# Low-weight passes over 64 rows, f16 row maxima and new engine orders in a cross-attention and FFN kernel

## What was changed

- Of `xc`, slot 2 held the context's high part over its rest. A slot 3 is added, with the rest over the high part. The pass with the weights' high part goes over 128 rows of slot 3. The pass with the weights' rest goes over 64 rows, the context's high part alone, half of the units in rows 0 to 63 and half in rows 64 to 127, each into another PSUM bank; the product of the two rests is left out. A letter `h` or `f` of the place says which kind of pass comes first.
- The row maxima are written as f16 and transposed as f16, with an f16 identity.
- The loads of the gate and down weights are issued by ScalarE's queue, those of the up weights by SyncE's; the ones of `km` slots 0 and 1 are written by ScalarE at its third step.
- All five lists are new; the longest lag is 6 and was 7. VectorE has the new function `head_total`, for an item that is in none of the lists.

```diff
-SETUP_AT = (1, 24)
-SCALE_WEIGHTS_AT = (3, 0)
+SETUP_AT = (1, 15)
+SCALE_WEIGHTS_AT = (2, 0)
...
 PE_ORDER = orders("""
-    xt@7/n7 mt:b@5/n6 mx:1a@4/w10 gu:0@7/w3 gu:1@7/n0 s:2b@5/w1 av:0b@6/w2 av:1b@6/w1 mx:1b@4/w20 s:1b@5/w3
-    s:0b@5/w1 s:3b@5/w3 mx:0a@4/w01 down@7/n4 mx:0b@4/w03 yt@6/n5 av:1a@5/w1 mt:a@4/n4 g:b@4/w3 s:1a@4/w2
-    s:0a@4/w1 av:0a@5/w0 k:a@3/w2 g:a@3/w1 s:3a@4/w3 s:2a@4/w0 k:b@3/w2
+    av:1a@4/w0 mt:a@3/n6 av:0b@4/w2 k:b@2/f0 s:3a@3/w3 s:2a@3/w1 mx:1b@2/w32 k:a@2/h0 av:0a@4/w1 g:a@3/h2
+    s:1a@3/w3 s:3b@3/w1 s:1b@3/w0 mx:0a@2/w32 s:0b@3/w1 av:1b@4/w0 g:b@2/h1 mx:0b@2/w32 down@6/n1 s:2b@3/w3
+    xt@5/n5 s:0a@3/w0 mx:1a@2/w13 mt:b@2/n4 gu:1@5/n5 yt@4/n1 gu:0@5/w1
 """)
 ACT_ORDER = orders("""
-    exp:1a@5 exp:0a@5 p_hi:2b@6 xn2@7 k_hi:a@4 g_hi:a@4 exp:3a@5 exp:2a@5 xt_hi@7 max_row:b@5 k_hi:b@4 p_hi:2a@5
-    p_hi:1a@5 p_hi:3a@5 tanh:0@7 tanh:1@7 x_hi@3 exp:2b@5 h_hi:1@7 h_hi:0@7 exp:1b@5 exp:0b@5 p_hi:0a@5 exp:3b@5
-    p_hi:1b@5 p_hi:3b@5 c_hi@2 p_hi:0b@5 xn@2 max_row:a@4 g_hi:b@4
+    exp:3b@4 exp:1b@4 exp:0b@4 p_hi:0b@4 p_hi:1b@4 p_hi:1a@4 g_hi:b@3 xn2@6 exp:2b@4 xt_hi@6 exp:0a@4 p_hi:3b@4
+    tanh:1@6 max_row:b@3 c_hi@1 p_hi:0a@4 h_hi:1@6 tanh:0@6 xn@1 max_row:a@3 x_hi@1 p_hi:2b@4 h_hi:0@6 k_hi:b@2
+    exp:3a@3 exp:2a@3 p_hi:3a@3 k_hi:a@2 p_hi:2a@3 g_hi:a@3 exp:1a@3
 """)
 DVE_ORDER = orders("""
-    g_lo:b@5 nmr2@7 rsum:0a@6 norm:0a@6 stats@1 k_lo:a@4 g_lo:a@4 mean@1 xt_lo@7 max:2a@4 max:3a@4 k_lo:b@4
-    gate:0@7 nmr@2 gate:1@7 up:1@7 up:0@7 rsum:0b@6 h_lo:1@7 norm:0b@6 h_lo:0@7 eps@1 rsum:1b@6 norm:1b@6 max:3b@4
-    max:2b@4 max:0a@4 max:1a@4 finish@7 max:1b@4 x2@6 stats2@6 rsum:1a@5 mean2@6 norm:1a@5 eps2@6 max:0b@4
+    norm:0a@5 k_lo:a@3 g_lo:a@4 max:1a@3 max:0a@3 nmr2@6 rsum:1b@5 norm:1b@5 stats@0 max:0b@3 max:1b@3 finish@7
+    g_lo:b@3 xt_lo@6 nmr@1 max:2a@3 x2@5 gate:1@6 up:1@6 max:3a@3 stats2@5 h_lo:1@6 gate:0@6 rsum:1a@4 mean@0
+    norm:1a@4 up:0@6 rsum:0b@4 norm:0b@4 mean2@5 h_lo:0@6 eps2@5 eps@0 k_lo:b@2 max:3b@2 max:2b@2 rsum:0a@4
 """)
 POOL_ORDER = orders("""
-    x_lo@4 p_lo:1a@6 p_lo:0a@6 rstd2@7 p_lo:3b@6 p_lo:1b@6 p_lo:0b@6 c_lo@3 rstd@2 p_lo:2b@6 p_lo:3a@5 p_lo:2a@5
-    sum:0a@6 sum:1a@6 sum:2a@6 sum:0b@6 sum:1b@6 sum:2b@6
+    c_lo@2 p_lo:2a@4 rstd@1 p_lo:0b@4 sum:0b@5 sum:1b@5 sum:2b@5 x_lo@2 p_lo:1b@4 p_lo:3b@4 p_lo:1a@4 p_lo:0a@4
+    p_lo:2b@4 rstd2@5 p_lo:3a@3 sum:0a@4 sum:1a@4 sum:2a@4
 """)
 SP_ORDER = orders("""
-    move_lo:b@4 load_pair@6 move_hi:a@4 store@7 move@3 load_x@0 load_c@1 move_lo:a@3 move_hi:b@3
+    load_c@1 move_hi:a@4 move_lo:a@4 move@3 move_hi:b@3 load_pair@4 move_lo:b@3 load_x@0 store@7
 """)
 
...
+        ident16 = sb("ident16", [P, P], F16)
...
-        xc = sb("xc", [P, 4, 3, N], F16)
+        xc = sb("xc", [P, 4, 4, N], F16)
...
-        nmax = sb("nmax", [P, 2, IT, H])
+        nmax = sb("nmax", [P, 2, IT, H], F16)
...
-                    sp.dma_start(xc[D:P, slot, 1:3, :], own[:, 1:4:2, :]).then_inc(mv_x[slot], 16)
+                    sp.dma_start(xc[0:D, slot], own).then_inc(mv_x[slot], 16)
+                    sp.dma_start(xc[D:P, slot, 1:4:2, :], own[:, 1:3, :]).then_inc(mv_x[slot], 16)
 
...
-                for j in range(H // 2):
-                    o = dst[:, j * N:(j + 1) * N]
-                    mm(o, a_hi[:, j * P:(j + 1) * P], xc[:, slot, 2, :], start=True, stop=False)
-                    last = mm(o, a_lo[:, j * P:(j + 1) * P], xc[:, slot, 2, :], start=False, stop=True)
-                last.then_inc(done["k"], 1)
+                def halves(opens):
+
+                    for j in (0, 2, 1, 3):
+                        odd = j // 2
+                        rows = slice(odd * D, (odd + 1) * D)
+                        last = mm(dst[:, j * N:(j + 1) * N], a_lo[rows, j * P:(j + 1) * P], xc[rows, slot, 2 + odd, :],
+                                  start=opens and j % 2 == 0, stop=not opens and j % 2 == 1)
+                    return last
+
+                def whole(opens):
+                    for j in range(H // 2):
+                        last = mm(dst[:, j * N:(j + 1) * N], a_hi[:, j * P:(j + 1) * P], xc[:, slot, 3, :],
+                                  start=opens and j % 2 == 0, stop=not opens and j % 2 == 1)
+                    return last
+
+                first_pass, last_pass = (halves, whole) if where[0] == "h" else (whole, halves)
+                first_pass(True)
+                last_pass(False).then_inc(done["k"], 1)
             def values(e, k, where):
                 slot, dst = e.off % 4, duo[int(where[1])]
                 pe.wait_ge(mv_x[slot], e.landed(4, X_MOVES))
-                for jt in range(IT):
-                    o, c_t = dst[:, jt * HC:(jt + 1) * HC], xc[:, slot, 2, jt * P:(jt + 1) * P]
-                    mm(o, c_t, b_hi[:], start=True, stop=False)
-                    last = mm(o, c_t, b_lo[:], start=False, stop=True)
-                last.then_inc(done["g"], 1)
+
+                def halves(opens):
+                    for jt in range(IT):
+                        rows = slice(jt * D, (jt + 1) * D)
+                        last = mm(dst[:, jt * HC:(jt + 1) * HC], xc[rows, slot, 2 + jt, jt * P:(jt + 1) * P], b_lo[rows, :],
+                                  start=opens, stop=not opens)
+                    return last
+
+                def whole(opens):
+                    for jt in range(IT):
+                        last = mm(dst[:, jt * HC:(jt + 1) * HC], xc[:, slot, 3, jt * P:(jt + 1) * P], b_hi[:], start=opens,
+                                  stop=not opens)
+                    return last
+
+                first_pass, last_pass = (halves, whole) if where[0] == "h" else (whole, halves)
+                first_pass(True)
+                last_pass(False).then_inc(done["g"], 1)
             def max_rows(e, k, where):
-                dst = bank(int(where[1]))
+                dst = bank(int(where[1]))[:, 0:N // 2].bitcast(F16)
                 pe.wait_ge(done["max"], count("max", e, final("max", e, range(4))))
                 for it in range(IT):
-                    last = nc.tensor.transpose(dst[0:H, it * P:(it + 1) * P], nmax[:, e.off % 2, it, :], ident[:])
...
-            act.wait_ge(const_done, 1)
-            head_ones(0)
-            head_ones(1).then_inc(ones_done, 1)
+            load_gate_or_up(act, 0)
+            down = down_w.rearrange("(k p) i -> p k i", p=P)
+            act.dma_start(down_raw[:, :, 0:INTER], down).then_inc(ld_f, 16)
+            act.dma_start(down_raw[:, :, INTER:INTER + TAIL], down[:, :, FT * P:INTER]).then_inc(ld_f, 16)
+            act.dma_start(ds_col[:], down_s.rearrange("(k p) -> p k", p=P),
+                          allow_slow_non_contiguous=True).then_inc(ld_f, 16)
+            for n in range(2):
+                act.dma_start(bout_col[n * D:(n + 1) * D, :], bout.rearrange("(p a) -> p a", a=1)).then_inc(ld_f, 16)
...
                 scored(e)
-                copy(xc[D:D + H, e.off % 4, 0, :], in_bank("mt", e)[0:H, 0:N]).then_inc(done["max_row"], 1)
+                copy(xc[D:D + H, e.off % 4, 0, :], in_bank("mt", e)[0:H, 0:N // 2].bitcast(F16)).then_inc(done["max_row"], 1)
...
             def step(g, t):
+                if isinstance(g, int) and 2 * g + t == 2:
+                    act.wait_ge(const_done, 1)
+                    head_ones(0)
+                    head_ones(1).then_inc(ones_done, 1)
...
                             pattern=[[-1, P]], channel_multiplier=1).then_inc(const_done, 1)
+            pool.wait_ge(const_done, 1)
+            G.tensor_copy(ident16[:], ident[:])
```

More of the change, by code:

```diff
@@ L272, in tile_of @@
             where = WHERE[kind, k, who]
-            return duo[int(where[1 + part])][:] if where[0] == "w" else bank(int(where[1]))
+            return bank(int(where[1])) if where[0] == "n" else duo[int(where[1 + part])][:]
         def in_bank(kind, e, k=0, part=0):
@@ L296, in batches_of @@
             return [At(pr.g, 4, 2 * pr.off + odd, NB) for odd in range(2)]
+        SUMMED = {who: "total" if ("total" in PLACES and (0, who) in PLACES["total"]) else "sum" for who in "ab"}
+        LAST_SUM = {who: 0 if SUMMED[who] == "total" else 2 for who in "ab"}
         READER = {"mx": ("max", lambda k, i: 2 * k + i), "av": ("norm", lambda k, i: k), "k": ("k_lo", lambda k, i: 0),
@@ L345, in walk, with load_gate_or_up @@
                     step(g, t)
+        def load_gate_or_up(eng, n):
+            w_ap, dst, s_ap, col = ((gate_w, gate_raw, gate_s, gs_col), (up_w, up_raw, up_s, us_col))[n]
+            eng.dma_start(dst[:, 0:FT, :], w_ap[0:FT * P].rearrange("(k p) n -> p k n", p=P)).then_inc(ld_f, 16)
+            eng.dma_start(tail_raw[n * TAIL:(n + 1) * TAIL, :], w_ap[FT * P:INTER]).then_inc(ld_f, 16)
+            eng.dma_start(col[:, 0:FT], s_ap[0:FT * P].rearrange("(k p) -> p k", p=P),
+                         allow_slow_non_contiguous=True).then_inc(ld_f, 16)
+            eng.dma_start(ts_col[n * TAIL:(n + 1) * TAIL, :],
+                         s_ap[FT * P:INTER].rearrange("(p a) -> p a", a=1)).then_inc(ld_f, 16)
```

(32 more changed lines are left out.)

## The program it belongs to

```python
def xattn(x, context, Wq, Wkv, Wout, bout):          # 8 heads of 64
    q = jnp.einsum('oc,bcn->bon', Wq, x)
    kv = jnp.einsum('oc,bcm->bom', Wkv, context)
    k, v = jnp.split(kv, 2, axis=1)
    q, k, v = (split_heads(q), split_heads(k), split_heads(v))
    attn = jax.nn.softmax(jnp.einsum('bhdi,bhdj->bhij', q, k), axis=-1)
    out = jnp.einsum('bhij,bhdj->bhid', attn, v)
    out = jnp.transpose(out, (0, 1, 3, 2)).reshape(b, HIDDEN, -1)
    return jnp.einsum('oc,bcn->bon', Wout, out) + bout[None, :, None]

def ffn(x, ...):                                     # 256 -> 704 -> 256
    g = jnp.einsum('th,ih->ti', xf, gate_w) * gate_s
    u = jnp.einsum('th,ih->ti', xf, up_w) * up_s
    return jnp.einsum('ti,hi->th', jax.nn.silu(g) * u, down_w) * down_s

x = x + xattn(layernorm(x), ctx, ...)                # x, ctx: (64, 64, 256) f32
x = x + ffn(layernorm(x), ...)
```

## Where the time went without the edit

| | before |
|---|---|
| median of 3 runs, us | 948.03 (946.45 to 948.59) |
| profiled execution, its own time, us | 948.64 |
| its span, us | 946.8 |
| mean granted TensorE clock | 0.987 |
| busy over the span: PE, PEld | 862.8 us (91%), 680.7 us (72%) |
| busy over the span: DVE, ACT, POOL | 753.4 (80%), 764.6 (81%), 767.9 us (81%) |
| PE busy in 0 to 40 and in 900 to 947 us | 19.71 and 30.18 us |

### Profiler output for the unedited kernel

The page is one execution under the profiler, slowest core; times in us unless marked ns, Lnnn a source line. Parts: engine busy times, 40 slices in busy tenths (PEclk is TensorE's granted clock), DMA queues, the critical chain, the costliest instruction groups (busy, mean ns, idle before and its releaser), DMA issues.

```text
span 946.8 us, 32623 instructions
## 1 busy us (share of the span) xinstructions
PE 862.8 (91%) x12458; PEld 680.7 (72%) x12458; DVE 753.4 (80%) x1280; ACT 764.6 (81%) x1035; POOL 767.9 (81%) x584
## 2 busy tenths in 40 slices
PE   3678999999999999999999999999999999999984
PEld 3356777777777777777777777777777777777773
DVE  5767888888888888888888888888888888888652
ACT  2387898888888988888899888888988888889841
POOL 1137888988888899888888988888889888888990
PEclk9989999999999999999999999999999999999996
DMA  6433332334333323333432333333323333332100
GB/s 168 104 82 85 100 90 78 85 94 104 79 97 102 80 69 89 101 88 87 102 100 66 80 91 101 82 94 102 80 72 90 96 92 85 99 94 75 32 14 12
DMA packets 68134, 81.40 MB, mean 86 GB/s; under 512 B 13104, under 2 KB 43184, under 8 KB 68080
## 3 DMA queue, kind: packets, MB, share of 16 engines
q1 hardware_dynamic: 68080, 80.65, 33.0%
HBM read 15.60 MB, written 4.19 MB: 21 GB/s over the span
## 4 chain that ended last, share of the span: by engine, by line
POOL 25%; issue 24%; ACT 18%; PE 16%; DVE 14%; SPq 1%; POOLq 1%; DMA 1%; ACTq 0%; DVEq 0%
POOL p_lo L925 19%; ACT p_f L628 6%; ACT p_hi L608 5%; DVE nmax L760 4%; POOL heads L940 4%; PE duo L489 3%; PE duo L501 3%; ACT kk_hi L608 3%; PE duo L490 3%; PE duo L586 2%; DVE heads L776 2%; DVE duo L846 1%; ACT late L691 1%; PE duo L575 1%; DVE late L838 1%
## 5 line engine op out<-in xcount | busy, mean ns | idle before, releaser
L925 POOL TENSOR_TENSOR p_lo<-p_f,p_hi 128x1024 f16<-128x1024 f32 x256 | 540.9, 2135 | 82.2 <-ACT p_hi L608 82.2
L760 DVE TENSOR_REDUCE nmax<-duo 128x4 f32<-128x1024 f32 x256 | 303.4, 1218 | 38.9 <-PE duo L501 38.9
L628 ACT ACTIVATE p_f<-duo 128x1024 f32<-128x1024 f32 x256 | 252.5, 1028 | 88.2 <-PE duo L490 87.0
L608 ACT ACTIVATE p_hi<-p_f 128x1024 f16<-128x1024 f32 x256 | 259.8, 1057 | 0.0
L489 PE MATMUL duo<-xc,km 128*128 128x256 f16 x1024 | 240.4, 276 | 8.8 <-ACT p_f L628 7.7
L490 PE MATMUL duo<-xc,km 72*128 72x256 f16 x1024 | 240.0, 275 | 0.0
L519 PE MATMUL duo<-g_hi,p_hi 128*128 128x65 f16 x2048 | 196.5, 195 | 3.4 <-POOL p_lo L925 1.9
L521 PE MATMUL duo<-g_hi,p_lo 128*128 128x65 f16 x2048 | 196.6, 194 | 0.0
L520 PE MATMUL duo<-g_lo,p_hi 128*128 128x64 f16 x2048 | 196.4, 193 | 0.0
L519 PEld LDWEIGHTS duo<-g_hi,p_hi 128*128 128x128 f16 x2048 | 187.1, 98 | 6.7 <-issue 2.1
L520 PEld LDWEIGHTS duo<-g_lo,p_hi 128*128 128x128 f16 x2048 | 186.6, 99 | 0.8
(11 more groups left out here) (92 smaller groups left out, 1471.9 us busy)
## 6 DMA issues: line engine op xcount, KB each, us to landing
km<-kk_hi SPq DMA_DIRECT2D x128, 256.0 KB, 3.7
km<-kk_lo SPq DMA_DIRECT2D x128, 128.0 KB, 2.3
xc<-stage SPq DMA_DIRECT2D x64, 96.0 KB, 2.2
x_in<-in_x_dram SPq DMA_DIRECT2D x32, 128.0 KB, 2.1
c_in<-in_ctx_dram SPq DMA_DIRECT2D x32, 128.0 KB, 2.1
xc<-stage SPq DMA_DIRECT2D x64, 64.0 KB, 2.0
x_pair<-in_x_dram SPq DMA_DIRECT2D x32, 128.0 KB, 2.1
out_dram<-late SPq DMA_DIRECT2D x32, 128.0 KB, 1.7
```

The lines of the kernel that those rows point to most:

```text
L608: return nc.scalar.activation(o, i, ACT.Copy)
L628: nc.scalar.activation(p_f[:, e.off % 2, u].rearrange("p h n -> p (h n)"), in_bank("s", e, u), ACT.Exp).then_inc(done["exp"], 1)
L760: V.tensor_reduce(nmax[:, e.off % 2, it, 4 * odd:4 * odd + 4], in_bank("mx", e, it, odd).rearrange("p (h n) -> p h n", n=N), AX_X, ALU.max ...
L925: G.tensor_tensor(row(p_lo[:, e.off % 2, u]), row(p_f[:, e.off % 2, u]), row(p_hi[:, e.off % 2, u]), ALU.subtract).then_inc(done["p_lo"], 1)
```

## Expected

The prediction took TensorE's work to bound the kernel in the steady part: 948 us less 45 of TensorE work, plus 8 given back for GpSimd, less 6 in fill and drain, gave 905 us, between 884 and 930.

## Measured

New time over old: 0.9644, so faster.

| | before | after |
|---|---|---|
| median, us | 948.25 (946.45 to 948.59) | 912.80 (912.12 to 916.8) |
| ratio to before | | 0.9644 (0.963 to 0.9658) |
| profiled span, us | 946.8 | 910.3 |
| one pair in the steady part, us | 27.28 | 26.13 |
| span less 32 pairs, us | 74.0 | 74.0 |

What follows compares the result with a forecast made beforehand.

Steps and rivals of the forecast that it cites:

- TensorE sets the pace before, as it is 96% busy: Steady part of the kernel before: TensorE, busy 707.55 of 740 us, was taken to set a pair's 27.2 us.
- The 64-row passes take 30 us of TensorE's work away: Low-weight passes of keys and values, side by side in 64 rows: 0.47 us less a batch, 30 us over 64 batches.
- The side-by-side spacing: Maxima's four 64-row passes of 512 columns: two and two side by side were said to leave one spacing, 0.23 us.
- The f16 transposes save 15 us: The 128 transposes of row maxima on TensorE: busy 24.9 us as f32, about 10 expected in f16, 15 less.
- the 10 us expected of them in f16: Busy time the prediction expected for the 128 transposes of row maxima in f16, against 24.9 us as f32.
- 8 us are given back as GpSimd comes near: GpSimd needs 24.0 us a pair, TensorE then about 24.6; as they nearly meet, 8 us of gain was given back.
- A shorter lag takes 6 us off fill and drain: Longest lag falls from 7 pairs to 6, so fill and drain lose a sparsely filled step: 6 us less.
- The split FFN loads, the f16 reduction and the larger moves are worth nothing: Second FFN weight queue, acting only in the first microseconds, VectorE's f16 reduction and larger moves: no gain or cost counted.
- The way to the other side: Shorter lags crowd p_hi, p_lo and attention passes; TensorE waits over 1.5 us more a pair: 955 us; slower had 0.07.

## Review

### Why the prediction was right in its time and wrong in its reason

The main cause of the measured 912.8 us is the new set of lists: the orders in which the five engines walk their work, with their lags, PSUM places and setup places. With the new lists, and TensorE's passes and transposes as before, the kernel took 917.2 us, a ratio of 0.9689 (0.9659 to 0.9719) to before; with everything else and the old lists it took 950.1 us, 1.0037 (1.0019 to 1.0056). A pair of batches took 27.28 us before, 26.28 with the lists alone and 26.13 after. TensorE's idle time fell from 1.21 to 0.38 us a pair.

The prediction said 905 us, between 884 and 930, by less work on TensorE. Point by point:

- *TensorE sets the pace before, as it is 96% busy.* This step failed. With the old lists and the lighter passes TensorE had, by the starts of its units, about 0.28 us a pair less to do (an estimate: four units save 0.22 us each and pay six changes between 128 and 64 rows at 0.10), and a pair took 27.32 us, no less than the 27.28 before. The chain of waits that ended last ran only 16% through TensorE before and 30% in that kernel, against 69% with the new lists and the old passes and 70% after. The idle 4% was the larger reserve: 31.0 us of 700, of which matmuls waited 16.9 for VectorE to free a PSUM tile, and all but 10.1 went. The Trainium skill, page "Perfetto Trace Analysis", section "Identifying the Most-Contended Engine", says that the busy share of matmuls is no good measure of how close TensorE is to its limit. The traces agree in part: with the new lists and the same passes the busy time itself fell from 26.07 to 25.88 us a pair, but the whole gain, 1.00 us a pair, stayed within the 1.21 us that the busy share left idle.
- *The 64-row passes take 30 us of TensorE's work away.* Mis-sized by four: with the rest passes of keys and values put back over 128 rows under the new lists the kernel took 919.7 us, and a pair 0.23 us more, 0.23 * 32 = 7 us. The side-by-side spacing was read rightly from the maxima, 0.11 us for 256 columns. The change of rows was left out: 0.10 us on the way in and again on the way out. Turning one unit round, which adds one such pair of changes and no matmul, raised the time of a pair by 0.21 us and the kernel to 918.9 us. The price could have been read before: the four 64-row passes of the row maxima took 0.62 us by their busy time, and by their starts 0.54 us to the next unit, for two spacings of 0.22.
- *The f16 transposes save 15 us.* They save none, and the 10 us expected of them in f16 came from no row. Under the new lists, with the rest passes of keys and values over 128 rows, f16 maxima gave 26.36 us a pair and 919.7 us, f32 ones 26.28 and 917.2. f16 may cost 0.09 * 32 = 3 us, but the intervals of the two times overlap. The busy time of the transposes did fall, from 24.9 to 17.7 us, and the time did not follow.
- *8 us are given back as GpSimd comes near.* GpSimd was idle for 700 - 644.1 = 56 us of the steady 700 after, and the chain of waits that ended last has 0% of it. Where the two changes of rows gave TensorE 0.2 us more to do, all of it appeared in the time of a pair. There is no sign of this term.
- *A shorter lag takes 6 us off fill and drain.* The span less 32 pairs is 74.0 us before and after. The premise was wrong as well: TensorE's longest lag fell from 7 to 6, but VectorE still finishes a pair, and SyncE still stores it, at lag 7. The lists gave nothing here and 1.00 * 32 = 32 us in the steady part, which the prediction had not counted at all.
- *The split FFN loads, the f16 reduction and the larger moves are worth nothing.* No sign against it: the old lists with all three gained nothing, and the span less 32 pairs stayed at 74.0 us. VectorE's maxima took 1218 ns each before and 1220 after.
- *The way to the other side: the new orders make TensorE wait over 1.5 us more in every pair.* The opposite happened: its idle time fell by 0.83 us a pair.

The sum was near by luck: one term of 32 us was missing, and about 40 us of others did not exist. What stays open is which of the lists' places matters most. The wait of the maxima for the normalisation is the largest that went, 16.9 us of 700, but the lists were only exchanged as a whole.

### What to carry to other kernels

When several engines walk fixed lists and one is 96% busy, look at its waits and at the chain of waits before taking work off it. Here a unit that reuses a PSUM tile two places behind its last writer waited 0.7 us in every pair, while the lighter passes were worth 0.23; that curing this one wait alone would have brought the gain is not shown. Count a change between 128-row and 64-row matmuls as 0.1 us each way, so that halving 0.44 us of passes earns nothing when they stand alone; put 64-row units next to each other. Size a unit by the starts of it and its successor, not by its group's busy time.

### What the runs showed of the hardware

- A change between 128-row and 64-row matmuls costs 0.10 us of TensorE at a granted clock of 1.00: 1.41 against 1.21 us for the same matmuls with two changes more.
- Two f32 transposes of 128 columns, with 8 columns of weights, took 0.22 us from start to successor. In f16, in the same place of the same list, they started 0.12 us behind the attention pass ahead of them and not 0.03, so that from this pass to the unit behind them it was 0.33 against 0.25 us.
- Behind the 64-row passes of the maxima the two types were alike: 0.75 us in f16 and 0.76 in f32, from the start of the maxima to the unit behind the transposes.
